# Local scores of a linear-attention stage: full fp32 matmuls in place of three products of split parts

## What was changed

In the linear stage the two tiles `qk_hi` and `qk_lo` become one fp32 tile `qk`. ScalarE copies the projection into it (scaled for q) in full fp32, with as many instructions as before. VectorE no longer subtracts: it waits its turn and raises `proj_split` without touching data. TensorE forms each of the four 128-by-128 tiles of local scores with one matmul of fp32 operands in place of three of fp32r parts. The softmax stages keep their code.

```diff
@@ -409,7 +409,10 @@
             return new_sem(f"{tag}_{name}")
 
 
-        qk_hi, qk_lo = (sb(f"qk_{s}", [P, 2, 2, SEQ], F32R) for s in ("hi", "lo"))
+        if linear:
+            qk = sb("qk", [P, 2, 2, SEQ])
+        else:
+            qk_hi, qk_lo = (sb(f"qk_{s}", [P, 2, 2, SEQ], F32R) for s in ("hi", "lo"))
         v_hi, v_lo = (sb(f"v_{s}", [P, 2, TPS, GW], F32R) for s in ("hi", "lo"))
         e = sb("e", [P, 2, E_ALL])
         pt_hi, pt_lo = (sb(f"pt_{s}", [P, E_ALL], F32R) for s in ("hi", "lo"))
@@ -617,7 +620,10 @@
                 else:
 
                     pe.wait_ge(a_read, SU * (STEPS * g + n) + SU + (0, None, 1)[unit])
-                a_hi, a_lo = (phi_hi, phi_lo) if linear else (qk_hi, qk_lo)
+                if linear:
+                    a_hi, a_lo = phi_hi, phi_lo
+                else:
+                    a_hi, a_lo = qk_hi, qk_lo
                 if linear:
                     pe.wait_ge(phi_q_done, 1 + STEPS * g + n + 1)
                     pe.wait_ge(phi_k_done, 1 + STEPS * g + n + 1)
@@ -645,8 +651,7 @@
                 pe.matmul(out, ident_bf[:, :], local_bf[:, :], start=True, stop=False)
                 for i in range(TPS):
                     at = slice(P * i, P * i + P)
-                    last = product(pe, out[:, at], qk_hi[:, 0, buf, at], qk_lo[:, 0, buf, at],
-                                   qk_hi[:, 1, buf, at], qk_lo[:, 1, buf, at], False, i == TPS - 1)
+                    last = pe.matmul(out[:, at], qk[:, 0, buf, at], qk[:, 1, buf, at], start=False, stop=i == TPS - 1)
                 last.then_inc(local_done, 1)
 
             def turn(g, n):
@@ -759,7 +764,7 @@
             def qk_part(g, j, n):
                 pos = (q_at, k_at)[j](n)
                 act.wait_ge(proj_done, 3 * STEPS * g + pos + 1)
-                act.activation(qk_hi[:, j, n % 2, :], proj_ps[:, pos % PROJ_BANKS, :], ACT.Copy,
+                act.activation((qk if linear else qk_hi)[:, j, n % 2, :], proj_ps[:, pos % PROJ_BANKS, :], ACT.Copy,
                                scale=SCALE if j == 0 else 1.0).then_inc(proj_hi, 1)
 
             def feature_parts(g, j, n):
@@ -879,7 +884,10 @@
                 pos, at = (q_at, k_at)[j](n), (slice(None), j, n % 2, slice(None))
                 bank = proj_ps[:, pos % PROJ_BANKS, :]
                 dve.wait_ge(proj_hi, 3 * STEPS * g + pos + 1)
-                if j == 0:
+                if linear:
+                    dve.wait_ge(proj_split, PROJ_BANKS + 3 * STEPS * g + pos)
+                    dve.sem_inc(proj_split, 1)
+                elif j == 0:
                     dve.scalar_tensor_tensor(out=qk_lo[at], in0=bank, scalar=SCALE, in1=qk_hi[at].bitcast(F32),
                                              op0=ALU.mult, op1=ALU.subtract).then_inc(proj_split, 1)
                 else:
```

## The program it belongs to

```python
q_b, k_b, v_b = (proj(Wq), proj(Wk), proj(Wv))       # blocks of BS = 64 tokens
scores = jnp.einsum('bhntk,bhnsk->bhnts', q_b, k_b) * SCALING
attn = jax.nn.softmax(scores.astype(jnp.float32), axis=-1).astype(dt)
local = jnp.einsum('bhnts,bhnsk->bhntk', attn, v_b)
phi = lambda z: jnp.clip(jax.nn.elu(z * ps + pb) + 1.0, 0.0, 10.0)
phi_q = phi(q_b)
phi_k = phi(k_b)
...
    S = S + jnp.einsum('bhtk,bhtv->bhkv', pk, vn)
    Z = Z + pk.sum(axis=-2)
    num = jnp.einsum('bhtk,bhkv->bhtv', pq, S)
    den = jnp.maximum(jnp.einsum('bhtk,bhk->bht', pq, Z), EPS)[..., None]
...
hybrid = (local + glob).reshape(b, H, t, K).transpose(0, 2, 1, 3).reshape(b, t, H * K)
return hybrid @ Wo + bo
```

## The kernel as it stood

| | us |
|---|---|
| median of 3 runs | 3415.55 |
| lowest, highest | 3408.31, 3421.55 |
| span of the profiled execution | 3412.1 |
| TensorE busy (share of the span) | 3204.0 (94%) |
| VectorE busy | 2099.7 (62%) |
| ScalarE busy | 1679.7 (49%) |
| GpSimd busy | 1070.6 (31%) |

### Profiler output for the unedited kernel

One profiled execution on the slowest core, in us unless ns is written; L12 is line 12 of the kernel. 1 busy time (PEld: TensorE's weight loads), 2 busy tenths in 40 slices (PEclk: granted clock), 3 DMA queues, 4 the chain that ended last, 5 costly groups with the idle time before them and its releaser, 6 DMA issues. The chain is left out here.

```text
span 3412.1 us, 54828 instructions
## 1 busy us (share of the span) xinstructions
PE 3204.0 (94%) x18697; PEld 2706.4 (79%) x18760; DVE 2099.7 (62%) x4330; ACT 1679.7 (49%) x3975; POOL 1070.6 (31%) x1411
## 2 busy tenths in 40 slices
PE   6999999978999987999999998699999998899999
PEld 5888888866777766888888887588888887677777
DVE  6555555555454458888888887655555555544455
ACT  4555555542333326666666665455555554233332
POOL 2232323220111106565665665223232322111110
PEclk9999999998999998999999999799999999899999
DMA  2000000000000000000000000100000000000000
GB/s 64 1 14 13 14 13 14 1 20 28 24 24 24 1 19 20 1 20 8 16 11 4 17 1 1 38 1 14 14 14 13 13 1 20 28 24 24 24 1 25
DMA packets 81292, 53.73 MB, mean 16 GB/s; under 512 B 10508, under 2 KB 77836, under 8 KB 81036
## 3 DMA queue, kind: packets, MB, share of 16 engines
q1 hardware_dynamic: 81036, 50.43, 5.1%
HBM read 48.32 MB, written 2.10 MB: 15 GB/s over the span
## 5 line engine op out<-in xcount | busy, mean ns | idle before, releaser
L529 POOL TENSOR_TENSOR f2at_e<-f2at_e,f2at_rden 128x512 f32<-128x512 f32 (+3 forms) x256 | 176.6, 722 | 480.2 <-DVE f2at_rden L944 480.2
L529 POOL TENSOR_TENSOR f1at_e<-f1at_e,f1at_rden 128x512 f32<-128x512 f32 (+3 forms) x256 | 176.6, 722 | 478.8 <-DVE f1at_rden L944 478.8
L529 POOL TENSOR_TENSOR aa_e<-aa_e,aa_rden 128x512 f32<-128x512 f32 (+3 forms) x256 | 212.6, 859 | 178.6 <-DVE aa_rden L951 178.6
L784 ACT ACTIVATE f1at_e<-f1at_s_ps,f1at_nmax 128x512 f32<-128x512 f32 (+3 forms) x256 | 132.9, 526 | 126.5 <-DVE f1at_nmax L918 126.5
L784 ACT ACTIVATE f2at_e<-f2at_s_ps,f2at_nmax 128x512 f32<-128x512 f32 (+3 forms) x256 | 132.9, 526 | 126.3 <-DVE f2at_nmax L918 126.3
L1494 DVE TENSOR_TENSOR f2ex_prod<-f2ex_u_ps,f2ex_silu 128x512 f32<-128x512 f32 x100 | 69.2, 692 | 177.4 <-ACT f2ex_silu L1460 177.3
L1494 DVE TENSOR_TENSOR f1ex_prod<-f1ex_u_ps,f1ex_silu 128x512 f32<-128x512 f32 x100 | 69.2, 692 | 177.1 <-ACT f1ex_silu L1460 177.0
L918 DVE TENSOR_REDUCE f2at_nmax<-f2at_s_ps 128x1 f32<-128x512 f32 (+3 forms) x256 | 113.3, 484 | 101.3 <-PE f2at_s_ps L636 101.2
L918 DVE TENSOR_REDUCE f1at_nmax<-f1at_s_ps 128x1 f32<-128x512 f32 (+3 forms) x256 | 113.3, 484 | 100.8 <-PE f1at_s_ps L636 100.7
L961 DVE TENSOR_TENSOR f2at_pt_lo<-f2at_t_ps,f2at_pt_hi 128x384 fp32r<-128x384 f32 (+1 forms) x192 | 103.8, 596 | 96.2 <-ACT f2at_pt_hi L802 96.2
L961 DVE TENSOR_TENSOR f1at_pt_lo<-f1at_t_ps,f1at_pt_hi 128x384 fp32r<-128x384 f32 (+1 forms) x192 | 103.7, 596 | 96.3 <-ACT f1at_pt_hi L802 96.3
(11 more groups left out here) (399 smaller groups left out, 12313.8 us busy)
## 6 DMA issues: line engine op xcount, KB each, us to landing
f1ex_raw_up<-eg_w SPq DMA_DIRECT2D x25, 128.0 KB, 2.3
f1ex_raw_up<-eu_w SPq DMA_DIRECT2D x25, 128.0 KB, 2.4
f1ex_raw_dn<-ed_w SPq DMA_DIRECT2D x25, 128.0 KB, 2.5
f2ex_raw_up<-eg_w SPq DMA_DIRECT2D x25, 128.0 KB, 2.3
f2ex_raw_up<-eu_w SPq DMA_DIRECT2D x25, 128.0 KB, 2.3
f2ex_raw_dn<-ed_w SPq DMA_DIRECT2D x25, 128.0 KB, 2.4
x<-x_in SPq DMA_DIRECT2D x4, 512.0 KB, 5.5
f1at_raw_vo<-wv SPq DMA_DIRECT2D x4, 512.0 KB, 4.0
```

The lines of the kernel that those rows point to most:

```text
L529: last = pool.tensor_tensor(w, w, rden[:, n % 2, int(linear), i:i + 1].to_broadcast([P, WIDTH[i]]), ALU.mult)
L784: last = act.activation(e[:, buf, E_AT[i]:E_AT[i] + WIDTH[i]], s_ps[:, (SU * n + unit) % S_BANKS, start:start + WIDTH[i]], ACT.Exp, bias=n ...
```

## Timing with the edit

About level: a run takes 0.37% less time than it did.

| | before | after |
|---|---|---|
| median, us | 3416.29 (10 runs) | 3402.92 (10 runs) |
| lowest to highest, us | 3408.31 to 3421.55 | 3399.01 to 3407.89 |
| span of the profiled execution, us | 3412.1 | 3402.2 |

The kernel became 13.4 us faster: ratio 0.9963, 95% interval 0.9954 to 0.9972. The forecast was 3374 us with a range of 3342 to 3425. The time lies in the range, but only about a third of the 41 us came. Read from the two traces, the linear stage, from the start of its first matmul to the start of its last, went from 841.8 to 828.6 us. That is 13.2 us less, as much as the medians differ. The two profiled spans differ by only 9.9 us, because in the second trace the code outside the stage, which the change leaves alone, took 3.3 us longer.

A forecast was written before the change was run, and what follows sets the result against it. The prediction took TensorE to set the pace in the linear-attention stage. From 3415.5 us it subtracted 28 us for cheaper local scores and 13 us for shorter score-bank waits, giving about 3374 us, range 3342 to 3425.

The forecast's parts named there:

- The cost of the full fp32 product: Linear stage, local scores: a full fp32 tile costs about 0.23 us against 0.34 us, saving 28 us over 64 steps.
- That this time reaches the end: Linear stage: TensorE's 28 us comes off the kernel time whole, as ScalarE and GpSimd have room.
- The relief of VectorE: Linear stage: without two subtractions a step, TensorE waits less for VectorE's reading of a score bank, 13 us in all.
- The slower side: Local scores: four parts each pay 0.11 us, tile 0.45 us, 28 us more work, about 3437 us; chance 0.12.

## Afterwards

### Why the forecast was wrong in its size

**The cost of the full fp32 product: right.** It was put, as an estimate, at about 0.23 us for a 128-by-128 tile of local scores against 0.34 us for the three split products, 28 us in all. A tile takes two matmuls that start about 0.11 us apart, so some 0.22 us. (The working called a 128-column matmul no cheaper than one of 256 columns; it is 0.11 against 0.12 us, which changes nothing.) Turning and local scores went from 2.62 to 2.14 us a step; the v projection behind them takes 0.03 us longer up to times-v even where nothing is waited for: 1470 against 1440 ns, with the shorter VectorE chain as with the low part made earlier. So a slower TensorE behind the fp32 matmuls explains no more than that of the missing gain. That leaves 0.45 us a step, 29 us over 64 steps. Summed over the whole stage, turning and local scores are 29.8 us shorter. The Trainium skill ("FP8 and Floating Point Precision", TensorE Precision Notes) speaks of four passes for true fp32; the trace shows two weight loads and two matmuls a tile, each at the pace of a single narrow one, and cannot show what happens inside them.

**That this time reaches the end: wrong, and the main cause of the missing gain.** The forecast subtracted TensorE's saving whole: it said "ScalarE and GpSimd keep their work and have room", and so counted one wait of TensorE only, the one for a bank of the scores. But times-v, the product of the turned attention weights with v, needs the low part of those weights. VectorE makes it behind the reading of the last score unit, two small instructions on the sums and two on the q features, in an order and a length that the change did not touch: 3.72 us from the start of the last score unit, before and after. With the long local scores TensorE came there when it was ready, in all but a few steps. With the short ones it waits in nearly every step: in a stretch of 720 us of the stage the weight loads of times-v stood idle for it 10 times before and 58 times after, 10.9 and 32.6 us in total. Not all of that idling delays TensorE. What it costs is read from the starts of the matmuls: an ordinary step lost 1662 - 1470 = 192 ns ahead of times-v and 1940 - 1861 = 79 ns inside it, 0.27 us of the 0.45. Summed over all steps of the stage, the part from the v projection up to times-v grew by 12.5 us and times-v by 4.1, and everything else by less than 0.1: -29.8 + 12.5 + 4.1 = -13.2, against 13.4 us measured between the medians.

The experiment that isolates it cut one VectorE instruction of that chain, the clip of the q features, from 512 to 8 columns in each kernel, which made it 0.26 us shorter. The changed kernel fell by 14.0 us, from 3402.92 to 3388.95, and lost 0.25 us of waiting in an ordinary step. The kernel before fell by 4.0 us, from 3416.58 to 3412.60, and its ordinary steps did not move. With the chain that much shorter the change is worth 23.7 us instead of 13.4. Moving the low part ahead of the q clip in VectorE's order took the changed kernel to 3394.71 us, but also the old one to 3407.64 us, because it removed rare long waits there. Those two still differ by only 12.9 us, as part of the saving then goes into waits further ahead in the step, among them one of the turning for GpSimd's weights. So the wait at times-v is what held the gain back in the kernel as it stands, and it is not the only thing that would.

**The relief of VectorE: mechanism wrong, and the term did not come.** The forecast gave the two missing subtractions 13 us by a shorter wait for the score bank. That wait is untouched: 33.1 us before, 33.7 us after in those 720 us. It runs from TensorE's scores through VectorE's first reading back to TensorE, and in the ordinary step VectorE stood ready and idle when those scores came (0.58 us before, 1.10 us after), so nothing queued ahead mattered. With only the subtractions gone the kernel took 3412.94 us, 4.0 us less. With only the matmuls changed it took 3413.10 us, and the subtractions were worth 10.2 us on top. So neither half alone gives more than 4 us. That 10.2 is near the 13 of the forecast is luck, as it comes by another way. Part of that way is shown: in two steps of most groups of sixteen VectorE and ScalarE run late, and with the subtractions the wait at times-v is longer there, in one of them because a VectorE instruction on the features took 1.38 us instead of 0.69 when GpSimd had started first. This gives 5.1 us with the short matmuls and 4.3 with the split ones.

**The slower side: did not come.** Four parts at 0.11 us each would have made turning and local scores 0.44 us longer; they became 0.48 us shorter.

What is left open: why the subtractions are worth 10.2 us on top of the short matmuls and only 4.0 us alone. Within the linear stage the traces show 7.7 and 4.3 us, of which the waits at times-v explain 5.1 and 4.3; the rest of the 10.2 us is not explained.

### What to carry to other kernels

When the busiest engine gets shorter, ask for each of its later parts how long its input was ready before it was asked for: that slack is the most that can be saved ahead of that part, and busy shares do not tell it. Here the slack was some 0.2 us against 0.45 us saved (0.45 less the 0.27 that was lost again). Taking one such wait away can bring up the next, so the saving is not owed in full even then. Where two engines hand work back and forth, the wait of the one does not shrink with the queue of the other if that other was idle when the work came. Two halves of a change can be worth little alone and more together (here 3.9 and 4.0 us, and 13.4), so a gain is best measured for each half on top of the other.

### What was not expected of the hardware

- A VectorE instruction on SBUF can be held by GpSimd's running instruction. The in-place clip of the q features (128x512) took 1.15 us where the same operation for k took 0.43 us, and 8 columns instead of 512 still took 0.89 us. In 63 of 64 steps it ended 0.28 us (512 columns) or 0.03 us (8 columns) after an instruction of GpSimd ended. In the one step where GpSimd was idle it took 0.43 us (8 columns: 0.17), and the one clip for k that ran beside GpSimd took 1.39 us. A VectorE instruction of only 4 columns, the lower bound on the sums, took 1.00 to 1.26 us instead of 0.17 in seven steps, each time until an instruction of GpSimd on a piece of the weights (about 2.4 us) had ended. These are steps 4 and 14 of the sixteens, which have the longest waits at times-v in the changed kernel. The feature instruction with two SBUF inputs took 0.69 us when it started first and 1.38 us when GpSimd had. The Trainium skill ("SBUF — State Buffer", SBUF: two separate sides) says that the two engines share a port pair, and that of a GpSimd instruction and a VectorE one in a two-port mode or with two SBUF inputs, whichever starts first holds it for the whole instruction. The trace agrees for the instruction with two inputs, and for the clip if it runs in such a mode, which the trace does not tell.
- An fp32r matmul of 128 columns costs about 0.11 us, one of 256 columns 0.12, of 384 columns 0.17 and of 512 columns 0.23. So under 256 columns fewer columns save next to nothing. The weight loads of the 128-column ones start 0.11 us apart too, but that they set the pace was not tested. A full fp32 product of 128 columns costs two such matmuls, about 0.22 us, and so less than three split ones.
- A wait at a weight load can be labelled "issue" and still be a wait for VectorE: the one of the changed kernel at times-v went from 31.5 to 3.4 us when VectorE's order was changed.
